# First attention with float16 pairs: four heads at partitions 0, 32, 64, 96, all groups resident, exponentials of two heads at a time

**Profile.** How to read it: one execution, slowest core, us unless ns; L and a number is a source line. 1 busy time by engine, 2 the same in 40 slices (tenths; PEclk the granted TensorE clock), 3 DMA queues, 4 the chain that set the end, 5 groups by cost and what they waited for, 6 DMA issues and landing times. The chain is left out here.

```text
span 955.6 us, 19582 instructions
## 1 busy us (share of the span) xinstructions
PE 876.2 (92%) x7334; PEld 465.2 (49%) x7334; DVE 731.0 (76%) x1675; ACT 601.4 (63%) x1230; POOL 173.4 (18%) x131
## 2 busy tenths in 40 slices
PE   3999889999999999999998887899999999998797
PEld 2344433344344334345544443566666666665444
DVE  7857877788888888735457876699899899898655
ACT  5534323566666667674635645798888888887264
POOL 4010130023432451400002530000000000000154
PEclk9999979999999999999999999899999999999999
DMA  5020342542552451011210100578878777777101
GB/s 122 1 89 3 109 120 51 96 71 61 107 94 57 92 97 42 13 68 47 88 45 0 45 1 1 97 140 123 139 128 147 126 142 131 135 137 133 24 1 45
DMA packets 176918, 75.60 MB, mean 79 GB/s; under 512 B 154648, under 2 KB 172744, under 8 KB 175304
## 3 DMA queue, kind: packets, MB, share of 16 engines
q1 hardware_dynamic: 176824, 74.36, 39.2%
HBM read 30.53 MB, written 5.85 MB: 38 GB/s over the span
## 5 line engine op out<-in xcount | busy, mean ns | idle before, releaser
L1025 ACT ACTIVATE PT<-bank 128x512 f32<-128x512 f32 (+2 forms) x320 | 154.4, 559 | 101.5 <-PE bank L1436 81.6
L1927 DVE CUSTOM_DVE_ANT_0 bank<-bank,stripS 128x128 f32<-128x128 f32 (+1 forms) x224 | 130.0, 605 | 28.0 <-PE bank L1360 27.0
L1631 PE MATMUL pair<-KH,QH 128*128 128x512 f16 (+3 forms) x576 | 116.1, 329 | 10.3 <-ACT P L1106 8.8
L1674 PE MATMUL bank<-PT,VH 128*128 128x128 f16 x1728 | 118.4, 220 | 3.5 <-DMA PT<-PS 3.4
L1674 PEld LDWEIGHTS bank<-PT,VH 128*128 128x128 f16 x1728 | 104.9, 99 | 20.7 <-DMA PT<-PS 4.9
L2091 DVE SCALAR_TENSOR_TENSOR PS<-P,rec,PS 128x1024 f16<-128x1024 f32 (+7 forms) x128 | 103.6, 810 | 13.8 <-ACT PS L1126 10.2
L1360 PE MATMUL bank<-KT,QT 96*128 96x512 bf16 (+2 forms) x336 | 103.0, 331 | 10.4 <-DVE MX L1927 8.5
L782 POOL TENSOR_TENSOR rstd<-veps,mhalf 128x4 f32<-128x4 f32 x12 | 12.3, 1022 | 518.5 <-DVE veps L1781 518.5
L1126 ACT ACTIVATE PS<-P,rec 128x1024 f16<-128x1024 f32 (+7 forms) x128 | 98.0, 766 | 7.2 <-DMA PT<-PS 3.6
L2066 DVE TENSOR_REDUCE mx<-pair 128x1 f32<-128x1024 f32 (+7 forms) x128 | 96.2, 752 | 7.4 <-PE pair L1633 5.4
L1417 PE MATMUL bank<-QT,KT 128*128 128x512 bf16 (+3 forms) x384 | 96.8, 327 | 3.0 <-ACT PT L1025 2.1
(11 more groups left out here) (186 smaller groups left out, 1623.7 us busy)
## 6 DMA issues: line engine op xcount, KB each, us to landing
KT<-qk_dram SPq DMA_DIRECT2D x21, 192.0 KB
stripS<-band_rows SPq DMA_DIRECT2D x28, 128.0 KB, 2.1
qk_dram<-parts SPq DMA_DIRECT2D x12, 256.0 KB, 2.2
stripT<-seq_dram SPq DMA_DIRECT2D x27, 88.0 KB, 8.4
q_raw<-w_gu SPq DMA_DIRECT2D x4, 512.0 KB, 10.5
w_raw<-w_dense SPq DMA_DIRECT2D x2, 1024.0 KB, 6.8
w_raw<-w_q SPq DMA_DIRECT2D x2, 1024.0 KB, 4.8
PT<-PS SPq DMA_TRANSPOSE x128, 3.7
```

The source lines that it names most:

```text
L1025: act.activation(PT[:, n % 4, hs[0]:hs[-1] + 1, 0:ni], src, ACT.Exp).then_inc(s["s2_exp"], 1)
L1631: ins = pe.matmul(out, QH1[:, h % 2, l, P * ib:P * (ib + 1)], KH1[:, r, h // (H1 // GR), HALF * c:HALF * c + nj], start=(i == 0), stop=(i ...
L1674: ins = pe.matmul(to, VH1[:, l, jb, DH * grp:DH * (grp + 1)], turned_block(m, r, jb), start=(jb == 0 and i == 0), stop=(jb == nb - 1 and i ...
L1927: dve.tensor_tensor_reduce(out, out, stripS[:, h, HALF - nj:HALF], 1.0, LOWEST, ALU.add, ALU.max, mx).then_inc(s["s1_max"], 1)
```

**Timings so far.**

| what | value |
|---|---|
| time before, median of 3 (lowest, highest) | 956.77 us (956.31, 956.84) |
| profiled execution, its own time / its span | 957.63 us / 955.6 us |
| TensorE busy | 876.2 us (92%) |
| VectorE busy | 731.0 us (76%) |
| ScalarE busy | 601.4 us (63%) |
| GpSimd busy | 173.4 us (18%) |
| second-look exponentials (L1025) | 320 operations, 154.4 us busy |
| first-look matmuls (L1360) | 336, 103.0 us busy |
| second-look matmuls (L1417) | 384, 96.8 us busy |
| V matmuls (L1456) | 768, 79.7 us busy |

**Reference program.**

```python
def _L0_attn_ref(hidden_states, Wq, Wk, Wv, Wo, learnable_bias, softmax_offset):
    ...
    q = _apply_rope(q, cos, sin); k = _apply_rope(k, cos, sin)
    scores = jnp.einsum('bhid,bhjd->bhij', q, k) * scale          # H = 32, D = 8
    bias = jnp.where(in_band, learnable_bias[:, clip(diag, 0, 127)], 0.0)
    scores = jnp.where(causal, scores + bias, -jnp.inf)
    m = jnp.maximum(jnp.max(scores, axis=-1), off)
    p = jnp.exp(scores - m[..., None])
    denom = jnp.sum(p, axis=-1) + jnp.exp(off - m)
    out = jnp.einsum('bhij,bhjd->bhid', p, v) / denom[..., None]
    return out @ Wo.T
x = x + 0.5 * _L0_ffn_ref(_layernorm(x), ...)
x = x + _L0_attn_ref(_layernorm(x), ...)
...
```

**Modification.** Queries and keys become two float16 parts each. Three products of parts stand in 24 rows of a 32-row tile, one head of the group at each of the partitions 0, 32, 64, 96; two rows of the negated maxima follow them (26 rows in the second look). All eight groups are loaded and kept; the padding of ones is set once. First looks alternate between the heads of a pair. The second look writes two heads to the two banks of a PSUM pair, adds the bands for that pair at once, and one exponential takes both heads (24 operations a group instead of 40); two pairs of banks alternate.

```diff
-TWO_ONES = struct.unpack("f", struct.pack("I", 0x3F803F80))[0]
+TWO_ONES = struct.unpack("f", struct.pack("I", 0x3C003C00))[0]
...
-QK_ROWS = 72
+QK_ROWS = 3 * D0
...
-        MT3 = z("MT3", [3 * GH, 2, S], BF16)
+        MTR = z("MTR", [2 * GH, 2, HALF], F16)
+        z.at = zone_z + 4096
         oS = z("oS", [P, S], F32)
         zone_kt = z.at
-        KT3 = z("KT3", [P, 3, GH, S], BF16)
-        QT0 = z("QT0", [P, GH, S], BF16)
+        K4 = z("K4", [P, NG, S], F16)
+        Q4 = z("Q4", [P, NG, S], F16)
...
-        M3 = z("M3", [P, TB, GH, 3], BF16)
-        mt = [z(f"mt{i}", [P, TB, GH], F32) for i in range(3)]
+        M2 = z("M2", [P, TB, GH, 2], F16)
+        mt = [z(f"mt{i}", [P, TB, GH], F32) for i in range(2)]
...
-        parts = z("parts", [P, 4, 3, 2, HALF], BF16)
+        parts = z("parts", [P, 4, 2, 2, HALF], F16)
...
+        PART_OF_ROW = ((0, 1, 0), (0, 0, 1))
+        SCORE_ROWS = QK_ROWS + 2
+
+        def head_rows(tile, g, h, rows, lo, n):
+            return tile[32 * h:32 * h + rows, g, lo:lo + n]
...
-        OUT_BANKS = [5, 0, 2, 3]
+        OUT_BANKS = [6, 0, 2, 3]
...
-        LOOK1 += [(g, h, k) for g in range(1, NG) for lo, hi in ((0, 4), (4, N1)) for h in range(GH) for k in range(lo, hi)]
+        LOOK1 += [(g, h, k) for g in range(1, NG) for lo, hi in ((0, 4), (4, N1))
+                  for h0 in range(0, GH, 2) for k in range(lo, hi) for h in (h0, h0 + 1)]
...
-        def score_tiles(u):
-
-            i0, ni = unit_columns(u)
-            return [(0, 1), (2, 3)] if 2 * ni <= HALF else [(0,), (1,), (2,), (3,)]
-
-        first2 = [sum(len(score_tiles(v)) for v in range(u)) for u in range(NU + 1)]
-        N2 = first2[NU]
-        LEAD, LEAD_FIRST, EARLY_PAIRS = 0, 6, 14
+        N2 = 2 * NU
+        LEAD, LEAD_FIRST, EARLY_PAIRS = 0, 6, 16
...
+        def at_s2(g, u, p):
+
+            return N2 * g + 2 * u + p
+
+        FIRST_TILES = 2 * 4
+
+        def score_pair(i2):
+            return pair[2 if i2 < FIRST_TILES else 1 + i2 % 2]
...
-        RING_BANKS = (0, 1, 5)
+        RING_BANKS = (0, 1, 6)
...
-        M_OPS = 6
+        M_OPS = 4
...
-                sp.dma_start(dst, parts[:, u, q, :, :]).then_inc(qk_out[half], 16)
-
-            def load_heads(g, cols, done):
-
-                heads = slice(GH * g, GH * (g + 1))
-                to_q = queries(g)
-                for r in range(3):
-                    src = qk_dram[1, :, :, heads, cols].rearrange("a j h t -> (a j) h t")
-                    sp.dma_start(KT3[24 * r:24 * (r + 1), g % 3, :, cols], src).then_inc(done, 16)
-                    n = D0 * (3 - r)
-                    src = qk_dram[0, r:3, :, heads, cols].rearrange("a j h t -> (a j) h t")
-                    sp.dma_start(to_q[24 * r:24 * r + n, :, cols], src).then_inc(done, 16)
-                    if r:
-                        src = qk_dram[0, 0:r, :, heads, cols].rearrange("a j h t -> (a j) h t")
-                        sp.dma_start(to_q[24 * r + n:24 * (r + 1), :, cols], src).then_inc(done, 16)
-
-            def load_group(g):
-                if g == 1:
-                    sp.wait_ge(s["v_mm"], TB // 2)
-                if g in (1, 2):
-                    sp.wait_ge(s["pads"], 2 * g + 2)
-                if g >= 3:
-                    sp.wait_ge(s["s2"], N2 * (g - 2))
-                load_heads(g, slice(0, S), qk_in[g % 3])
+                for a in range(3):
+                    if PART_OF_ROW[side][a] == q:
+                        dst = qk_dram[side, a, :, :, HALF * half:HALF * (half + 1)].rearrange("(b d) h t -> (d h) b t", b=2)
+                        sp.dma_start(dst, parts[:, u, q, :, :]).then_inc(qk_out[half], 16)
+
+            def load_heads(first, last, cols, done):
+
+                for h in range(GH):
+                    for side, tile in enumerate((Q4, K4)):
+                        src = qk_dram[side, :, :, GH * first + h:GH * (last - 1) + h + 1:GH, cols].rearrange("a j g t -> (a j) g t")
+                        sp.dma_start(tile[32 * h:32 * h + QK_ROWS, first:last, cols], src).then_inc(done, 16)
...
-                    sp.dma_start(queries(g)[ROWS:ROWS + 3, h, HALF * half:HALF * (half + 1)], MT3[3 * h:3 * h + 3, half, 0:HALF]).then_inc(m_in[half], 16)
+                    sp.dma_start(Q4[32 * h + QK_ROWS:32 * h + SCORE_ROWS, g, HALF * half:HALF * (half + 1)], MTR[2 * h:2 * h + 2, half, :]).then_inc(m_in[half], 16)
...
-            sp.wait_ge(s["pads"], 2)
+            sp.wait_ge(s["pads"], 1)
             for half in range(2):
-                for q, done in enumerate(("p_hi", "p_mid")):
+                for q, done in enumerate(("p_hi", "p_lo_d")):
                     for u in (2 * half, 2 * half + 1):
                         sp.wait_ge(s[done], u + 1)
                         write_part(u, q)
-                for u, done, n in (((0, "p_lo_d", 1), (1, "p_lo_d", 2)), ((2, "p_lo_d", 3), (3, "p_lo_d", 4)))[half]:
-                    sp.wait_ge(s[done], n)
-                    write_part(u, 2)
                 sp.wait_ge(qk_out[half], 16 * 6)
-                load_heads(0, slice(HALF * half, HALF * (half + 1)), (qk_first, qk_in[0])[half])
+                load_heads(0, 1, slice(HALF * half, HALF * (half + 1)), (qk_first, qk_in[0])[half])
             maxima_rows(0, 0)
-            load_group(1)
+            load_heads(1, 2, slice(0, S), qk_in[1])
+            load_heads(2, NG, slice(0, S), qk_in[2])
             for g in range(NG):
                 maxima_rows(g, 1)
-                if g + 2 < NG:
-                    load_group(g + 2)
...
-            def pad_rows(g):
-                pool.memset(KT3[64:P, g, :, :].bitcast(F32), TWO_ONES).then_inc(s["pads"], 1)
-                pool.memset(queries(g)[64:P, :, :].bitcast(F32), 0.0).then_inc(s["pads"], 1)
-
             pool.wait_ge(s["sp_lo"], 12)
-            pad_rows(0)
-            pool.wait_ge(s["pads"], 2)
+            pool.memset(K4[:, :, :].bitcast(F32), TWO_ONES).then_inc(s["pads"], 1)
+            pool.wait_ge(s["pads"], 1)
...
-                    for u in (2 * half, 2 * half + 1):
-                        act.wait_ge(s["p_r1"], u + 1)
-                        copy(parts[:, u, 1, :, :], rt[:, u, :, :]).then_inc(s["p_mid"], 1)
...
-                        for k, hs in enumerate(score_tiles(u)):
-                            i2 = at_s2(g, u, k)
+                        for p in range(2):
+                            i2 = at_s2(g, u, p)
                             act.wait_ge(s["s2"], i2 + 1)
-                            src = score_bank(i2)[:, 0:len(hs) * ni].rearrange("p (h n) -> p h n", h=len(hs))
-                            act.activation(PT[:, n % 4, hs[0]:hs[-1] + 1, 0:ni], src, ACT.Exp).then_inc(s["s2_exp"], 1)
-                            if k == 1 and UNITS2[u][1] == 0 and n:
-                                output_copy(n)
+                            src = score_pair(i2)[:, :].rearrange("p (h n) -> p h n", h=2)[:, :, 0:ni]
+                            act.activation(PT[:, n % 4, 2 * p:2 * p + 2, 0:ni], src, ACT.Exp).then_inc(s["s2_exp"], 1)
+                        if UNITS2[u][1] == 0 and n:
+                            output_copy(n)
...
                     if f == 3 and t == 0:
                         pe.wait_ge(s["dn_acc"], 2 * H1)
+                        pe.wait_ge(s["x_new"], TB + 2)
                     if f == 1 and t == 1:
                         pe.wait_ge(s["acc_ev"], 2 * NG)
-                        pe.wait_ge(s["x_new"], TB + 2)
                     for m, (b, name, freed) in enumerate(((4, "gate", "silu"), (6, "up", "h"))):
...
-                    pe.wait_ge(qk_in[g % 3], 16 * 8 * (g // 3 + 1))
+                    pe.wait_ge(qk_in[min(g, 2)], 16 * 8)
                 wait_ring(pe, use)
-                pe.matmul(ring_bank(use)[:, 0:nj], queries(g)[0:ROWS, h, P * ib:P * (ib + 1)], KT3[0:ROWS, g % 3, h, j0:j0 + nj],
+                pe.matmul(ring_bank(use)[:, 0:nj], head_rows(Q4, g, h, QK_ROWS, P * ib, P), head_rows(K4, g, h, QK_ROWS, j0, nj),
                           start=True, stop=True).then_inc(s["s1"], 1)
...
-            def look2(g, u, k):
+            def look2(g, u, p):
                 i0, ni = unit_columns(u)
-                i2 = at_s2(g, u, k)
-                if (g, u, k) == (0, 4, 0):
+                i2 = at_s2(g, u, p)
+                jb = UNITS2[u][1]
+                if i2 == FIRST_TILES:
                     pe.wait_ge(s["s1_max"], GH * N1)
-                    keep_clock(score_bank(i2), 12)
-                if UNITS2[u][1] == 0 and k == 0:
+                    keep_clock(score_pair(i2)[:, 0:HALF], 12)
+                if jb == 0 and p == 0:
                     pe.wait_ge(m_in[UNITS2[u][0]], 16 * GH * (g + 1))
-                if i2 < 2:
+                if i2 == 0:
                     pe.wait_ge(s["s1_max"], 16)
                     pe.wait_ge(s["m_ev"], 1)
-                elif i2 < FIRST_TILES:
+                elif i2 <= FIRST_TILES + 1:
+                    pe.wait_ge(s["s2_exp"], min(i2, FIRST_TILES))
```

(138 more changed lines are left out.)

**Effect.** Change in run time: +4.9%.

The changed kernel took 1018.93 us, median of 4 runs (997.57 to 1027.88), against 956.81 us before; the ratio is 1.049, 95% interval 1.037 to 1.061. The runs of this kernel differ in TensorE's mean granted clock: 0.904 and 0.889 in the two shorter ones (997.57 and 1010.65 us), 0.868 and 0.870 in the two longer ones (1027.21 and 1027.88 us). The ratio is taken over the two shorter runs alone, which lie 47 us above the kernel before, while the profile is of the run of 1027.21 us (span 1025.3 us), so the losses read from it are those of a longer run. The profile before has a clock of 0.987.

What follows compares the result with a forecast made beforehand. TensorE was taken to lead, VectorE just below; 2.5 to 3 us over about seven groups (19 us), 2 us in the last and 4 us ahead sum to 25 us, 956.8 to 932 us, range 912 to 954.

Steps and rivals of the forecast that it cites:

- Columns and passes stay, so alone each matmul costs what it did.: Looks of the first attention: with 24 or 26 rows instead of 96 or 128, a matmul alone takes unchanged time.
- The strongest way to slower: Row positions do not overlap, 16 further drains cost 3 us in each of eight groups: 977 us; slower 0.11.
- Score matmuls at different row positions run at once and a pair saves about 0.21 us: Second looks: 0.21 us apiece in a stream; run in pairs, 7.7 us a group falls by 3.8 us.
- The bands of both halves of a unit, split up, cost 3 us a group: Eight units a group: 16 more changes between looks and bands at about 0.2 us, 3 us back.
- A net gain of 2 us a group: Each group: 3.8 us from second looks, perhaps 1 us from first looks, less 3 us for bands; VectorE allows it.
- ScalarE starts earlier and waits less, 1 us a group: Exponentials begin after the first pair; the wait for bands, 39.4 us in the stretch, shrinks: perhaps 1 us a group.
- The start, 4 us shorter: Ahead of the first look: 2.35 us of VectorE remainders and 2.19 us of ScalarE copies leave the chain; 4 us.
- The last group, 2 us shorter: The last group of the first attention, which has no first looks, gains 2 us.

**Why the prediction was wrong.**

The main cause of the 62 us between the medians (47 over the two shorter of the four runs) is TensorE's clock. With 24 or 26 of 128 rows at work in the score matmuls, TensorE was granted 1.2 GHz instead of 2.4 GHz through most of the first attention, although it was nearly always busy: 70.35 of 75 us at a clock of 0.50. The number that shows it: the kernel before, with nothing changed but its score matmuls cut from 96 and 128 rows to 24, took 1115.71 us against 956.32, and in 35 us of its attention TensorE was busy all 35.00 at a clock of 0.50. The changed kernel with its rows raised to all 128 took 971.31 us at a clock of 0.99, where it had taken 1018.93; the 15 us over the kernel before that are left then, without overlap, are not the clock's. The slow clock hit everything TensorE does there: eight V matmuls went from 1.04 to 1.94 us.

- "Columns and passes stay, so alone each matmul costs what it did." This is the step that failed. It took the clock of 1.00 from the trace before for granted, in a change that took away three quarters or more of the rows. The seven groups with first looks went from 34.0 to 43.3 us each instead of to about 31.5. The strongest way to slower that the prediction named had no overlap and extra drains; the clock was not among its reasons.
- Score matmuls at different row positions run at once and a pair saves about 0.21 us: right, as far as the matmuls go. Four started within about 0.01 us of one another, and at full clock two of 512 columns took 0.39 us where two of 128 rows took 0.60. The Trainium skill, TensorEngine Tiling (Array Packing), Key Properties, says that tiles run independently; the trace agrees. With the 24 rows of all heads at one position, so that none could overlap, the kernel took 1144.83 us, 126 more than the changed one. Part of these 126 us is clock, 0.52 against 0.64 over the seven groups. What overlap would bring the kernel at a kept clock, put at 3.8 us a group, was not measured.
- The bands of both halves of a unit, split up, cost 3 us a group: mis-sized, if in part by its price. The prediction counted 16 more changes between looks and bands, in eight units; nine units have bands, so there are 18. With all rows in use, putting the bands of both pairs back together gave 1.0 us a group. ScalarE's later start is in that 1.0 us, so the changes alone may cost more.
- A net gain of 2 us a group with the overlap's 3.8 us in it: without overlap and at full clock the changed order lost 2.3 us a group (253.8 against 237.7 us in seven), of which the split bands are 1.0. The rest, 1.3 us a group, is not settled.
- ScalarE starts earlier and waits less, 1 us a group: wrong. Its wait before the exponentials went from 101.5 to 165.2 us, behind a TensorE at half speed. With all rows in use and a full clock it was still 114.9 us.
- The start, 4 us shorter: right in size. The first single first look of the main loop came at 160.2 instead of 164.9 us, though TensorE's clock was already down ahead of it. The first look of all came 2.3 us earlier, at 124.5 instead of 126.8 us; the rest of the 4.7 was gained behind it.
- The last group, 2 us shorter: wrong. From the last single first look to the end the changed kernel took 8.7 us more, and with all rows in use and a full clock still 2.6 us more.

How the clock goes down is seen in part. At 269 us the trace has TensorE waiting, busy 0.92 of 2 us, while VectorE was busy 1.90 and ScalarE 2.00; then the clock fell and did not come back while matmuls filled 13.08 of 14 us. With 64 rows at two positions (970.42 us) the clock fell behind the same wait of 0.97 us in four of the seven groups, for 7 to 10 us each, and stayed at 1.00 behind it at 208 and 390 us. With 128 rows the wait in that place was 0.75 us and the clock did not fall. The Trainium skill, TensorE: Matmul & The Clock Gate, What's actually happening, says that the clock is set by how busy TensorE has been. Here a TensorE with matmuls in flight 35.00 of 35 us stood at half clock, so this busy time alone did not predict it, and the measurement decides.

Two things went along with the rows in every run. The operands' values differ between these kernels (sums over heads, or products left out); no run varied values alone. And looks of 24, 26 or 64 rows stand in 32- or 64-row tiles between matmuls of 96 and 128 rows; no run parts the number of rows from this alternation. That cutting the rows of the looks takes the clock is shown; by which of these ways is not.

**What to carry to other kernels.**

Cutting the rows of a matmul saves no time by itself (a lone look of 512 columns took 0.39 us with 96 rows and with 24) and can cost half the clock of everything around it, so a change that packs small contractions into row tiles has to be judged with the granted clock, not with durations read at full clock. Before writing such a change, run the old kernel with only its rows cut: here one edit of six operands would have shown 1115.71 us. Matmuls that finish sooner can turn into waits: with 64 rows at two positions TensorE was busy 12.4 us less in the seven groups than with 128 rows (221.71 against 234.15), and the groups took 3.6 us less.

**What the runs showed that was not expected.**

- The granted clock followed rows, not busy time: 0.50 with TensorE busy 35.00 of 35 us at 24 rows, 1.00 with TensorE busy 32.37 of 35 us at 128 rows.
- Where the clock went down and up again, the executions of one kernel spread: 997.57 to 1027.88 us, with clocks of 0.904 to 0.868. The two kernels that stood at 0.50 through nearly all of the attention did not spread (1143.54 to 1146.08 and 1115.32 to 1117.04 us), and the kernel before, run beside the changed one, stayed within 956.31 to 958.26.
- The overlap of row positions kept the loss small: 1018.93 us with it, 1144.83 without, with both the overlap and a clock of 0.64 instead of 0.52 over the seven groups in the difference.
- Eighteen more changes between looks and bands a group cost 1.0 us net, about 0.06 us each.
